# Two stacked passes in place of three for the last 83 rows of a split-fp32 first layer

## The chip, the cores and the metric

The kernel runs on one core of one Trainium2 chip. The metric is device time in microseconds (us). Three runs of the kernel before gave 491.8, 495.07 and 495.02 us, median 495.02.

## The reference, cut to what matters

A recommender's product-interaction network, batch 1024, 26 categorical fields with embeddings of 64 values, 13 dense features:

```
z     = embeddings of the 26 fields                       (1024, 1664)
inner = all 325 products of two different embeddings      (1024, 325)
x     = concat(dense 13, z 1664, inner 325)               (1024, 2002)
h     = relu(x @ w1 + b1)                                 w1 (2002, 2002)
out   = sigmoid(h @ w2 + b2)                              (1024, 1)
```

Everything is fp32.

## The kernel before, in words

**Arithmetic.** The big product `x @ w1` is made of three products of rounded parts: `x_hi*w_hi + x_hi*w_lo + x_lo*w_hi`, where `hi` is the value rounded to the matmul's short fp32 form (float32r) and `lo` the remainder. The contraction runs over 2002 rows plus one row of ones for `b1`. It is cut into slices of 128 rows: slices k = 0 to 12 are z, and the "tail" (325 pair products, 13 dense values, the one) has 339 rows: slices 13 and 14 are full, slice 15 has 83 rows.

**Steps and turns.** The batch has 8 tiles of 128 samples, worked on in pairs; the 2002 columns of w1 are taken in two halves of 1002 (`CW` cuts a half in 502 and 500). A pair of tiles by a half is a *step*, so there are 8 steps, n = 0 to 7. A *turn* is one slice k of one step (in step 0 the two tiles take slices 0 to 10 one after the other, 11 turns each). In a turn of a full pair TensorE does 12 matmuls of about 500 columns: for each of the four accumulators (two tiles by two column groups, one PSUM bank each, `acc[0]` to `acc[3]`) one with each of the three part products. In slices 0 to 14 the four accumulators first get their two `x_hi` products (L361, L362), and then all four the `x_lo` product (L345). In slice 15, the last, an accumulator gets all three before the next one starts, so the accumulators are finished one after another, three matmuls apart.

**The second layer.** When an accumulator of step n is finished, VectorE reads it (`second_layer`, L552: relu, times w2, summed). The first matmul of step n+1 into the same bank (slice 0) waits for that reading (`acc_read`, L357). VectorE calls `second_layer` in the last turn of a step, ahead of everything else it does in that turn (L563).

**The w stream.** SyncE loads each slice of w (128 x 1002 values, 501 KB) into one of 4 buffers `w_raw` (slice 15 by three transfers: 69 rows, 13 rows and the bias row, L228 to L230). ScalarE rounds it into `w_hi` (L396), VectorE makes `w_lo` (L474). Both keep 6 buffers and do, in turn u, the slice of turn u+4.

**The x side.** GpSimd gathers the embeddings of the 8 tiles by 208 indirect DMAs. TensorE transposes them ("T" events, L297), ScalarE and VectorE split them into `x_hi`, `x_lo` and pack them as operands of the pair products ("O" events, L495, L497 on VectorE). "G" events are the pair products of a tile (8 groups of 4 matmuls, L312), whose results ScalarE reads for even groups and VectorE for odd ones (L425, L509). "R" (L520 to L526, VectorE) transposes the pair products and makes the tail rows by 25 small sums; "X" transposes the tail on TensorE (L322, three transposes), and ScalarE and VectorE split it (L432, L532).

**Order.** All engines follow one list, written by hand: `PLAN` gives for each tile the turn after which each event comes; decimals under .5 put it ahead of the w slice of that turn on ScalarE and VectorE, .5 and over behind it. Every engine is strictly in order. In PLAN, among others: T of tile 2's last batch at 26.9 (right behind slice 15 of step 0), O of tile 3 at 42 (slice 15 of step 1), G of tile 4 at 58.5, of tile 5 at 74.5 and of tile 6 at 90.5 (right behind slice 15 of steps 2, 3, 4), R of tile 6 at 91.5 and X at 92.5, X of tile 7 at 105.5 (right ahead of slice 15 of step 5). Steps 6 and 7 have no events.

Of the kernel before, what the change touches and what calls it, by code (L numbers as in the profile page):

```python
# [5 lines left out]
def product_interaction_mlp_kernel(nc, x_dense, x_sparse, emb, w1, b1, w2, b2, out):  # L6
# [13 lines left out]
    fp32 = mybir.dt.float32  # L20
# [6 lines left out]
    P = 128  # L27
# [9 lines left out]
    KT = FP + TT  # L37
    LAST = TAIL - (TT - 1) * P
# [26 lines left out]
    for n in range(1, STEPS):  # L65
# [26 lines left out]
            (23.2, 8)]  # L92
    plan = [(int(10 * u + 0.5), t, "TOGRX".index(kind), q, kind)
# [31 lines left out]

    with ExitStack() as ctx:
# [18 lines left out]
        x_lo = sb("x_lo", [P, XS, KT, P], f32r)  # L145
# [4 lines left out]
        tail = sb("tail", [P, TT * P], fp32)  # L150
# [33 lines left out]
        tail_done = sem("tail_done")  # L184
        w_hi_done = sem("w_hi_done")
# [24 lines left out]
        def raw_count(m):  # L210

            return 16 * sum(3 if TURN[i][1] == KT - 1 else 1 for i in range(m % RAW, m + 1, RAW))

        @block.sync
        def _(sp):
            sp.dma_start(idx[:], x_sparse.rearrange("(t p) f -> p t f", p=P)).then_inc(idx_in, 16)

            def load_piece(m):
                k, h = TURN[m][1], TURN[m][0] % HALVES
                cols, slot = slice(h * HSTEP, h * HSTEP + HW), m % RAW  # L220
                if m >= RAW:
                    sp.wait_ge(w_lo_done, m - RAW + 1)
                if k < KT - 1:
                    r = DENSE + P * k
                    sp.dma_start(w_raw[:, slot, :], w1[r:r + P, cols]).then_inc(w_in[slot], 16)
                else:
                    n = PAIRS - (TT - 1) * P
                    sp.dma_start(w_raw[0:n, slot, :], w1[HID - n:HID, cols]).then_inc(w_in[slot], 16)  # L228
                    sp.dma_start(w_raw[n:n + DENSE, slot, :], w1[0:DENSE, cols]).then_inc(w_in[slot], 16)
                    sp.dma_start(w_raw[n + DENSE:LAST, slot, :],  # L230
                                 b1[cols].unsqueeze(0)).then_inc(w_in[slot], 16)
# [42 lines left out]
        def _(pe):  # L274
# [43 lines left out]
            def transpose_tail(t):  # L318
                pe.wait_ge(tail_done, t + 1)
                bank_free(("X", t, 0))  # L320
                for j in range(TT):
                    last = nc.tensor.transpose(bank(("X", t, 0))[:, P * j:P * (j + 1)],  # L322
                                               tail[:, P * j:P * (j + 1)], ident[:])
                last.then_inc(transposed, 1)

            def multiply(m):
# [3 lines left out]
                rows = LAST if k == KT - 1 else P  # L330
# [7 lines left out]
                def chunk(c, t):  # L338
                    j = GROUP * c + t % GROUP
                    cols = slice(sum(CW[:c]), sum(CW[:c + 1]))  # L340
                    return j, acc[j][:, 0:CW[c]], w_hi[0:rows, slot, cols], w_lo[0:rows, slot, cols]

                def low_part(c, t):
                    j, o, wh, _ = chunk(c, t)
                    last = nc.tensor.matmul(o, x_lo[0:rows, t % XS, k, :], wh, start=False,  # L345
                                            stop=k == KT - 1)
                    if k == KT - 1 and j < len(acc) - 1:
                        last.then_inc(acc_made, 1)
                    return last

                pe.wait_ge(w_hi_done, m + 1)
                pe.wait_ge(w_lo_done, m + 1)
                for c in range(2):
                    for t in tiles:
# [5 lines left out]
                        hi = x_hi[0:rows, t % XS, k, :]  # L360
                        nc.tensor.matmul(o, hi, wh, start=k == 0, stop=False)  # L361
                        nc.tensor.matmul(o, hi, wl, start=False, stop=False)  # L362
                        if k == KT - 1:
                            last = low_part(c, t)
                if k < KT - 1:
                    for c in range(2):
                        for t in tiles:
                            if c == 0:
                                wait_x(x_lo_done, t)
                            last = low_part(c, t)  # L370
# [18 lines left out]
        def _(act):  # L389
            def split_piece(m):  # L390
                slot = m % SPL
                rows = LAST if TURN[m][1] == KT - 1 else P
# [37 lines left out]
            def high_tail(t):  # L430
                act.wait_ge(transposed, count("TX", ("X", t, 0)))
                nc.scalar.copy(x_hi[:, t % XS, FP:KT, :].rearrange("p k b -> p (k b)"),  # L432
                               bank(("X", t, 0))[:, 0:TT * P]).then_inc(x_hi_done, 1)
# [19 lines left out]
        def _(dve):  # L453
# [11 lines left out]
            nc.vector.memset(tail[:, TAIL:TT * P], 0.0)  # L465
            nc.vector.memset(tail[:, TAIL - 1:TAIL], 1.0)
# [3 lines left out]
            def split_piece(m):  # L470
                slot = m % SPL
                rows = LAST if TURN[m][1] == KT - 1 else P
                dve.wait_ge(w_hi_done, m + 1)
                nc.vector.tensor_tensor(w_lo[0:rows, slot, :], w_raw[0:rows, m % RAW, :],  # L474
# [39 lines left out]
            def make_tail(t):  # L514
# [6 lines left out]
                nc.vector.tensor_copy(tail[:, PAIRS:PAIRS + DENSE], dense[:, t, :])  # L521
                dve.wait_ge(turned, t + 1)
                for i in range(FIELDS - 1):
                    last = nc.vector.tensor_tensor(tail[:, row_of(i):row_of(i + 1)],  # L524
                                                   square[:, i, i + 1:FIELDS],
                                                   square[:, i + 1:FIELDS, i], ALU.add)  # L526
                last.then_inc(tail_done, 1)

            def low_tail(t):
                flat = "p k b -> p (k b)"  # L530
                dve.wait_ge(x_hi_done, count("TX", ("X", t, 0)))
                nc.vector.tensor_tensor(x_lo[:, t % XS, FP:KT, :].rearrange(flat),  # L532
                                        bank(("X", t, 0))[:, 0:TT * P],
                                        x_hi[:, t % XS, FP:KT, :].rearrange(flat),
                                        ALU.subtract).then_inc(x_lo_done, 1)
# [63 lines left out]
```

## Time and profile before

| | |
|---|---|
| median of 3 runs | 495.02 us |
| the profiled execution | 494.88 us |
| its span | 493.1 us |
| mean granted TensorE clock | 0.958 |
| TensorE busy | 95% of the span |
| VectorE, ScalarE, GpSimd busy | 66%, 51%, 49% |

Names of engines in the rows: PE is TensorE's matmul unit and PEld its weight load, DVE VectorE, ACT ScalarE, POOL GpSimd, SP SyncE. A matmul's start is exact, its duration is modelled and overlaps the next one's start, so that the price of a matmul is the distance between two starts. Lines of a timeline are merged where an engine repeats an instruction (x4 is four of them).

### The profile page before, as it was taken

The numbers are of one execution on the slowest core, as the hardware profiler recorded it, in microseconds if no ns is written. First come the engines' busy times: TensorE is split into PE (matmuls) and PEld (weight loads), VectorE is DVE, ScalarE is ACT, GpSimd is POOL, SyncE is SP. The second block draws the span as 40 slices with busy tenths as digits, with TensorE's granted clock in tenths as the row PEclk, the third lists the DMA queues.
The fourth block names the chain that finished last, engine by engine and source line by source line (L and its number), as shares of the span: only waits on it lengthen the run. The fifth ranks groups of instructions, "written<-read, shape, count | busy, mean of one in ns | idle before, by whom it ended". The sixth has DMA issues, their size and how long they took to land.

```text
span 493.1 us, 6190 instructions
## 1 busy us (share of the span) xinstructions
PE 466.8 (95%) x2113; PEld 399.5 (81%) x2113; DVE 324.4 (66%) x724; ACT 251.2 (51%) x438; POOL 240.9 (49%) x215
## 2 busy tenths in 40 slices
PE   8677989899999999999999999999999999999996
PEld 8566967887888889888978898889788878888884
DVE  3285598578756894798478767876976694436422
ACT  2365558538452864385437643774476433333311
POOL 5787788787778787788778877000000000000000
PEclk9797789779989999998999999999999999999999
DMA  6886648645756776477656756563446347556500
GB/s 157 230 269 179 162 105 230 176 104 111 189 113 187 174 205 170 112 187 212 150 110 161 243 138 156 148 210 93 133 162 185 94 154 242 171 166 204 154 5 0
DMA packets 28751, 78.29 MB, mean 159 GB/s; under 512 B 7696, under 2 KB 7704, under 8 KB 28720
## 3 DMA queue, kind: packets, MB, share of 16 engines
q1 hardware_dynamic: 22064, 71.07, 46.5%
q0 software_dynamic: 6656, 6.83, 11.8%
q8 instruction: 17, 0.28, 0.2%
q14 instruction: 14, 0.11, 0.1%
HBM read 77.87 MB, written 0.00 MB: 158 GB/s over the span
## 4 chain that ended last, share of the span: by engine, by line
PE 71%; POOL 17%; issue 6%; DVE 4%; DMA 1%; ACT 0%; ACTq 0%
PE acc L361 20%; PE acc L362 20%; PE acc L345 20%; POOL z L267 17%; PE side L312 9%; PE side L297 2%; DVE tail L524 1%; DVE square L520 1%; DVE gram L509 1%; DMA z<-in_L_rec_emb_tables_dram,idx 1%; DVE weighed L552 1%; PE side L322 1%; DMA idx<-in_r_x_sparse_dram 1%; ACT L449 0%; DVE w_lo L474 0%
## 5 line engine op out<-in xcount | busy, mean ns | idle before, releaser
L267 POOL DMA_INDIRECT z<-in_L_rec_emb_tables_dram,idx x208 | 239.9, 1153 | 66.4 <-issue 62.8
L361 PE MATMUL acc<-w_hi,x_hi 128*128 128x502 f32 (+3 forms) x512 | 209.0, 408 | 1.4 <-ACT x_hi L401 1.3
L362 PE MATMUL acc<-w_lo,x_hi 128*128 128x502 f32 (+3 forms) x512 | 203.9, 398 | 0.0
L474 DVE TENSOR_TENSOR w_lo<-w_raw,w_hi 128x1002 fp32r<-128x1002 f32 (+1 forms) x139 | 164.5, 1201 | 48.9 <-ACT w_hi L396 47.8
L396 ACT CAST w_hi<-w_raw 128x1002 fp32r<-128x1002 f32 (+1 forms) x139 | 140.7, 1032 | 56.5 <-PE acc L345 47.1
L345 PE MATMUL acc<-w_hi,x_lo 128*128 128x502 f32 (+3 forms) x512 | 145.4, 395 | 0.0
L361 PEld LDWEIGHTS acc<-w_hi,x_hi 128*128 128x128 f32 (+1 forms) x512 | 99.6, 195 | 21.3 <-issue 2.1
L345 PEld LDWEIGHTS acc<-w_hi,x_lo 128*128 128x128 f32 (+1 forms) x512 | 98.9, 193 | 20.6
L362 PEld LDWEIGHTS acc<-w_lo,x_hi 128*128 128x128 f32 (+1 forms) x512 | 99.3, 194 | 18.4
L312 PEld LDWEIGHTS side<-pair_v,pair_u 128*128 128x128 f32 x256 | 67.6, 347 | 3.5 <-issue 2.5
L312 PE MATMUL side<-pair_v,pair_u 128*128 128x104 f32 x256 | 66.6, 439 | 2.2 <-DVE pair_v L497 2.0
L509 DVE COPY gram<-side 32x104 f32<-32x104 f32 x128 | 33.5, 262 | 51.7 <-PE side L312 50.4
L425 ACT COPY gram<-side 32x104 f32<-32x104 f32 x128 | 30.6, 239 | 70.0 <-PE side L312 68.9
L401 ACT CAST x_hi<-side 128x512 fp32r<-128x512 f32 (+2 forms) x32 | 16.2, 507 | 74.0 <-PE side L297 74.0
L481 DVE TENSOR_TENSOR x_lo<-side,x_hi 128x512 fp32r<-128x512 f32 (+2 forms) x32 | 18.8, 589 | 38.5 <-ACT x_hi L401 38.3
L412 ACT ACTIVATE pair_v<-x_hi 64x512 fp32r<-64x512 f32 (+2 forms) x64 | 35.1, 549 | 0.4
L413 ACT CAST pair_u<-x_hi 64x512 fp32r<-64x512 f32 (+2 forms) x64 | 33.5, 524 | 0.0
L552 DVE SCALAR_TENSOR_TENSOR weighed<-acc,w2b 128x502 f32<-128x502 f32 (+1 forms) x32 | 20.5, 677 | 16.7 <-PE acc L345 16.6
L297 PE MATMUL side<-ident,z 128*128 128x128 f32 x104 | 17.7, 289 | 11.8 <-DMA z<-in_L_rec_emb_tables_dram,idx 11.8
L495 DVE CAST pair_u<-x_lo 64x512 fp32r<-64x512 f32 (+2 forms) x64 | 27.8, 434 | 1.4
L297 PEld LDWEIGHTS side<-ident,z 128*128 128x128 f32 x104 | 13.6, 149 | 16.5 <-DMA z<-in_L_rec_emb_tables_dram,idx 13.2
L497 DVE CAST pair_v<-x_hi 64x512 fp32r<-64x512 f32 (+2 forms) x64 | 26.5, 414 | 0.0
(33 smaller groups left out, 114.1 us busy)
## 6 DMA issues: line engine op xcount, KB each, us to landing
w_raw<-in_L_rec_w_dram SPq DMA_DIRECT2D x131, 501.0 KB, 4.4
z<-in_L_rec_emb_tables_dram,idx POOLq DMA_INDIRECT x208, 4.1
w_raw<-in_L_rec_w_dram SPq DMA_DIRECT2D x8, 270.1 KB
w2b<-in_L_rec_w_dram SPq DMA_DIRECT2D x1, 501.0 KB, 7.4
w2b<-in_L_rec_w_dram SPq DMA_DIRECT2D x1, 500.0 KB, 9.2
w_raw<-in_L_rec_w_dram SPq DMA_DIRECT2D x8, 50.9 KB
w_raw<-in_L_rec_b_dram SPq DMA_DIRECT2D x8, 3.9 KB
idx<-in_r_x_sparse_dram SPq DMA_DIRECT2D x1, 104.0 KB, 2.6
```

Of the source, the lines that this page charges most:

```text
L267: pool.indirect_dma_start(out=z[:, t % 2, K * f:K * (f + 1)], out_offset=None, in_=emb_rows, in_offset=bass.IndirectOffsetOnAxis(ap=idx[:, ...
L297: last = nc.tensor.transpose(bank(("T", t, q))[:, P * j:P * (j + 1)], z[:, t % 2, P * (first + j):P * (first + j + 1)], ident[:])
L312: last = nc.tensor.matmul(bank(("G", t, q))[0:SIDES * QUAD, wide * g:wide * (g + 1)], pair_u[:, :, :, b].rearrange("p s f -> p (s f)"), pa ...
L345: last = nc.tensor.matmul(o, x_lo[0:rows, t % XS, k, :], wh, start=False, stop=k == KT - 1)
L361: nc.tensor.matmul(o, hi, wh, start=k == 0, stop=False)
L362: nc.tensor.matmul(o, hi, wl, start=False, stop=False)
L396: nc.scalar.copy(w_hi[0:rows, slot, :], w_raw[0:rows, m % RAW, :]).then_inc(w_hi_done, 1)
L412: nc.scalar.mul(pair_v[0:K, f, :], high, 0.5)
L413: last = nc.scalar.copy(pair_u[0:K, :, f, :].rearrange("p s f b -> p f s b"), high.rearrange("p f (s b) -> p f s b", s=SIDES))
L425: last = nc.scalar.copy(gram[rows, at, :], of.rearrange("p (m j) -> p m j", m=GB)[:, :, FIELDS * s:FIELDS * (s + 1)])
L474: nc.vector.tensor_tensor(w_lo[0:rows, slot, :], w_raw[0:rows, m % RAW, :], w_hi[0:rows, slot, :], ALU.subtract).then_inc(w_lo_done, 1)
L509: last = nc.vector.tensor_copy(gram[rows, at, :], of.rearrange("p (m j) -> p m j", m=GB)[:, :, FIELDS * s:FIELDS * (s + 1)])
```

## The change

The 83 rows of slice 15 need three products, 249 rows in all. The change stacks them into two slices: slice 15 (`FIRST_K`) holds 45 rows of `x_hi` against `w_lo` and the 83 rows of `x_hi` against `w_hi` (128 rows); slice 16 (`SECOND_K`) holds the other 38 rows of `x_hi` against `w_lo` and the 83 rows of `x_lo` against `w_hi` (121 rows). Each of the two is one matmul for an accumulator, so a step ends with 4 + 4 matmuls where it ended with 12. A step now has 17 turns, and the kernel 147 where it had 139.

Copies of rows are needed. On the w side the tail rows are loaded twice by DMA (4 + 6 transfers for 3), ScalarE rounds both slices whole, and VectorE overwrites the first 45 and 38 rows of `w_hi` by the remainder. On the x side VectorE copies columns of `tail` (two copies behind the sums, with a wait on its own semaphore `tail_step`; one of the 25 sums is cut in two at column 256), TensorE transposes four pieces for three, ScalarE copies four, and `low_tail` is two subtractions, a wait and a copy for one subtraction. `place` moves PLAN's events so that each stays behind the same slice of the same step; slice 16 has no events, so events behind slice 15 now stand between slices 15 and 16.

```diff
+    FIRST_K = FP + TT - 1
+    SECOND_K = FIRST_K + 1
+    KT = SECOND_K + 1
+    COUNTED = [m for m in range(TURNS) if TURN[m][1] != SECOND_K]
+    def place(u):
+        return u if u < 0 else COUNTED[int(u)] + u - int(u)
+    def rest_rows(k):
+        pairs, w_pairs = REST - DENSE - 1, HID - (REST - DENSE - 1)
+        if k == FIRST_K:
+            yield 0, w_pairs, MORE
+            at = MORE
+        else:
+            yield 0, w_pairs + MORE, pairs - MORE
+            yield pairs - MORE, 0, DENSE
+            yield pairs - MORE + DENSE, None, 1
+            at = OTHER
+        yield at, w_pairs, pairs
+        yield at + pairs, 0, DENSE
+        yield at + pairs + DENSE, None, 1
...
-                for j in range(TT):
+                for j, at in enumerate([P * j for j in range(TT)] + [BASE + MORE]):
...
+                if k >= FIRST_K:
+                    for c in range(2):
+                        for t in tiles:
+                            j, o, w, _ = chunk(c, t)
+                            x = x_hi[:, t % XS, k, :] if k == FIRST_K else x_lo[0:LAST, t % XS, FIRST_K, :]
+                            last = nc.tensor.matmul(o, x, w[0:rows_of(k)], start=False, stop=k == SECOND_K)
+                            if k == SECOND_K and j < len(acc) - 1:
+                                last.then_inc(acc_made, 1)
+                    last.then_inc(w_used, 1)
+                    return
...
+                rows = {FIRST_K: MORE, SECOND_K: OTHER}.get(k, P)
+                low = w_lo if k < FIRST_K else w_hi
...
-                last.then_inc(tail_done, 1)
+                last.then_inc(tail_step, 1)
+                dve.wait_ge(tail_step, t + 1)
+                nc.vector.tensor_copy(tail[:, BASE - MORE:BASE], tail[:, BASE:BASE + MORE])
+                nc.vector.tensor_copy(tail[:, BASE + REST:BASE + 2 * REST],
+                                      tail[:, BASE:BASE + REST]).then_inc(tail_done, 1)
...
+                nc.vector.tensor_tensor(x_lo[:, t % XS, FIRST_K, :], bank(("X", t, 0))[:, TT * P:(TT + 1) * P],
+                                        x_hi[:, t % XS, SECOND_K, :], ALU.subtract).then_inc(rest_low, 1)
+                dve.wait_ge(rest_low, t + 1)
+                nc.vector.tensor_copy(x_lo[0:OTHER, t % XS, FIRST_K, :],
+                                      x_hi[0:OTHER, t % XS, SECOND_K, :]).then_inc(x_lo_done, 1)
```

## Rows read from the trace of the kernel before

**Rows 1.** The page's part 1: busy time, share of the span, instructions.

```profile
PE 466.8 (95%) x2113; PEld 399.5 (81%) x2113; DVE 324.4 (66%) x724; ACT 251.2 (51%) x438; POOL 240.9 (49%) x215
```

**Rows 2.** The page's part 2: granted TensorE clock in 40 slices, in tenths.

```profile
PEclk9797789779989999998999999999999999999999
```

**Rows 3.** Waits, whole span: who waited for whom, us in total, times, longest.

```profile
PE side L297 <- DMA z<-in_L_rec_emb_tables_dram,idx: 11.8, 4, 6.3
PE side L322 <- DVE tail L524: 4.7, 4, 1.7
ACT w_hi L396 <- PE acc L345: 47.1, 29, 1.8
ACT w_hi L396 <- DMA w_raw<-in_L_rec_w_dram: 7.5, 6, 3.4
```

**Rows 4.** Groups by line and shape: shapes, count, busy us, mean ns, idle before.

```profile
L474 DVE TENSOR_TENSOR w_lo<-w_raw,w_hi 128x1002 fp32r<-128x1002 f32 x131 | 155.1, 1201 | 44.5 <-ACT w_hi L396 43.5
L396 ACT CAST w_hi<-w_raw 128x1002 fp32r<-128x1002 f32 x131 | 132.7, 1032 | 52.5 <-PE acc L345 43.7 <-DMA w_raw<-in_L_rec_w_dram 7.5
```

**Rows 5.** Timeline of SyncE in step 7: start us, us, what is issued.

```profile
463.45 0.26 SPq L228 DMA_DIRECT2D w_raw<-in_L_rec_w_dram  x1
```

**Rows 6.** Timeline, end of step 6 and start of step 7.

```profile
441.72 0.40 PE L361 MATMUL acc<-w_hi,x_hi 83*128 83x502 f32 x1
...
442.18 0.40 PE L345 MATMUL acc<-w_hi,x_lo 83*128 83x502 f32 x1
...
442.62 0.68 DVE L552 SCALAR_TENSOR_TENSOR weighed<-acc,w2b 128x502 f32<-128x502 f32 x1 [3.84 <-PE acc L345]
...
443.22 0.08 DVE L552 DVE_READ_ACCUMULATOR weighed<-acc,w2b 128x1 f32 x1
...
446.32 1.05 PE L345 MATMUL acc<-w_hi,x_lo 128*128 128x502 f32 x4
```

**Rows 7.** Timeline, end of step 5 and start of step 6.

```profile
396.86 0.69 DVE L524 TENSOR_TENSOR tail<-square 128x8 f32<-128x8 f32 x8
...
397.61 0.55 PE L322 MATMUL side<-ident,tail 128*128 128x128 f32 x3 [1.10 <-DVE tail L524]
...
398.19 0.48 ACT L432 CAST x_hi<-side 128x384 fp32r<-128x384 f32 x1 [5.17 <-PE side L322]
...
399.78 0.68 DVE L552 SCALAR_TENSOR_TENSOR weighed<-acc,w2b 128x502 f32<-128x502 f32 x1
...
402.56 0.60 PE L345 MATMUL acc<-w_hi,x_lo 128*128 128x502 f32 x2
```

**Rows 8.** Timeline, end of step 1 and start of step 2.

```profile
174.55 1.04 ACT L396 CAST w_hi<-w_raw 128x1002 fp32r<-128x1002 f32 x1
...
176.35 1.07 PE L345 MATMUL acc<-w_hi,x_lo 128*128 128x502 f32 x4
```

**Rows 9.** Timeline, end of step 2 and start of step 3.

```profile
227.23 0.27 DVE L497 CAST pair_v<-x_hi 64x256 fp32r<-64x256 f32 x1
...
227.74 2.13 PE L312 MATMUL side<-pair_v,pair_u 128*128 128x104 f32 x8
...
232.94 1.25 PE L345 MATMUL acc<-w_hi,x_lo 128*128 128x502 f32 x4
```

**Rows 10.** Timeline, end of step 0 and start of step 1.

```profile
115.09 0.94 POOL L267 DMA_INDIRECT z<-in_L_rec_emb_tables_dram,idx  x1 [0.30 <-issue]
...
121.47 1.06 PE L345 MATMUL acc<-w_hi,x_lo 128*128 128x502 f32 x4
```

**Rows 11.** Timeline, end of step 4 to tile 6's tail in step 5.

```profile
344.90 0.45 PE L361 MATMUL acc<-w_hi,x_hi 128*128 128x502 f32 x1
...
345.13 1.09 DVE L509 COPY gram<-side 32x104 f32<-32x104 f32 x4
...
346.78 1.07 PE L345 MATMUL acc<-w_hi,x_lo 128*128 128x502 f32 x4
...
351.67 0.55 PE L322 MATMUL side<-ident,tail 128*128 128x128 f32 x3 [0.77 <-DVE tail L524]
```

More of the change, by code:

```diff
@@ L92, in product_interaction_mlp_kernel @@
             (23.2, 8)]
+    COUNTED = [m for m in range(TURNS) if TURN[m][1] != SECOND_K]
+    def place(u):
+        return u if u < 0 else COUNTED[int(u)] + u - int(u)
+    PLAN = [tuple([place(u) for u in places] for places in tile_plan) for tile_plan in PLAN]
+    WARM = [(place(u), n) for u, n in WARM]
     plan = [(int(10 * u + 0.5), t, "TOGRX".index(kind), q, kind)
@@ L210, in raw_count @@
         def raw_count(m):
-            return 16 * sum(3 if TURN[i][1] == KT - 1 else 1 for i in range(m % RAW, m + 1, RAW))
+            return 16 * sum(len(list(rest_rows(TURN[i][1]))) if TURN[i][1] >= FIRST_K else 1
+                            for i in range(m % RAW, m + 1, RAW))
         @block.sync
@@ L226, in load_piece @@
                 else:
[L227 to L231, printed above, removed]
+                    for at, row, n in rest_rows(k):
+                        of = b1[cols].unsqueeze(0) if row is None else w1[row:row + n, cols]
+                        sp.dma_start(w_raw[at:at + n, slot, :], of).then_inc(w_in[slot], 16)
             for m in range(LEAD):
@@ L340, in chunk @@
                     cols = slice(sum(CW[:c]), sum(CW[:c + 1]))
[L341 to L349, printed above, removed]
+                    return j, acc[j][:, 0:CW[c]], w_hi[:, slot, cols], w_lo[:, slot, cols]
                 pe.wait_ge(w_hi_done, m + 1)
                 pe.wait_ge(w_lo_done, m + 1)
+                if k >= FIRST_K:
[8 more added lines that the diff above has]
+                    return
                 for c in range(2):
@@ L359, in multiply @@
                             wait_x(x_hi_done, t)
-                        hi = x_hi[0:rows, t % XS, k, :]
+                        hi = x_hi[:, t % XS, k, :]
                         nc.tensor.matmul(o, hi, wh, start=k == 0, stop=False)
                         nc.tensor.matmul(o, hi, wl, start=False, stop=False)
[L363 to L370, printed above, removed]
+                for c in range(2):
+                    for t in tiles:
+                        if c == 0:
+                            wait_x(x_lo_done, t)
+                        j, o, wh, wl = chunk(c, t)
+                        last = nc.tensor.matmul(o, x_lo[:, t % XS, k, :], wh, start=False, stop=False)
                 last.then_inc(w_used, 1)
@@ L391, in split_piece @@
                 slot = m % SPL
-                rows = LAST if TURN[m][1] == KT - 1 else P
+                rows = rows_of(TURN[m][1])
                 act.wait_ge(w_in[m % RAW], raw_count(m))
```

53 lines of the change are left out of this document (33 added, 20 removed).

## The prediction

> **What bounds the kernel now.** I began with busy time: TensorE is busy 95% of the span, VectorE 66% and ScalarE 51% [rows 1]. So a matmul removed should shorten the run, unless what stands around it waits for another engine. Then the waits [rows 3]: TensorE waited 11.8 us for gathered embeddings, four times, all by 113.4 us, and 4.7 us for tails made by VectorE, four times. It never waited for a slice of w (no such row), and ScalarE, which rounds w, waits mostly for TensorE to free a buffer (47.1 us) and little for the transfers (7.5 us). Last, timelines of the seven places where one step ends and the next begins [rows 6 to 11], since the change works there. What to look for in them is who finishes last: TensorE with the 12 matmuls of slice 15, or VectorE with the four second-layer readings that free the accumulators.
>
> The quiet end, step 6 to 7 [rows 6], gives the prices. Slice 15 starts at 441.72, its third matmul at 442.18: 0.23 us for a matmul. The first accumulator's last matmul starts at 442.18, VectorE reads it at 442.62: 0.44 later. One reading is 0.68 us long (442.62 to the end of 443.22 + 0.08), and readings that don't wait start 0.60 apart (the second of step 5 starts at 399.78 [rows 7], behind one that started at 399.18, by the same row's distance of 442.62 to 443.22). The low products of the next slice 0, behind its 8 high ones, start at 446.32. Now three matmuls (0.69) lie between two finished accumulators, so VectorE's 0.60 keeps up, and each bank is free long before slice 0 wants it.
>
> **The change, part by part.** *Matmuls removed*: 4 for each step, 32 x 0.23 = 7.4 us, all on TensorE's path. This is the only gain.
>
> *The readings are no longer covered.* In slice 16 an accumulator gets one matmul, so all four finish within 0.92 us, but VectorE still needs 0.60 for each, and the next slice 0 wants the banks at once. Let f be the start of slice 15 and D the start of the first reading. Slice 16 starts at f + 0.92, the first accumulator can be read at D = f + 1.36. The fourth is free at D + 3 x 0.60 + 0.68; TensorE goes on some 0.06 later (the tail's last sum ends at 396.86 + 0.69 = 397.55, its waiter starts at 397.61 [rows 7]) and does two matmuls, the first with its weight load uncovered, which I take at 0.34 in place of 0.23 (an estimate; not below 0.23). The low products of slice 0 then start at E = D + 1.80 + 0.68 + 0.06 + 0.57 = D + 3.11. In the quiet case that is f + 4.47, against f + 4.60 now. So of the 0.92 us saved 0.8 comes back as a wait: gain 0.1 for step 6. At the end of step 7 nothing follows but the readings: the fourth starts at f + 1.36 + 1.80 = f + 3.16 where it now starts one matmul slot of the same pattern at about f + 2.94: loss 0.2.
>
> *At the other ends VectorE comes later still*, since slice 16's turn carries the readings, and VectorE now first does everything that belongs to slice 15's turn: the split of w for four turns on (1.2 us [rows 4], 1.1 from start to start), and the events that PLAN puts behind slice 15. In the kernel before, the readings came ahead of both.
> - Step 1 to 2 [rows 8]: tile 3's O goes ahead, then the split, whose w_hi ScalarE only starts at 174.55, behind its own O. It ends at 175.59, VectorE's split takes 1.12 more, D = 176.7, E = 179.8. Now the low products start at 176.35. Loss 3.5 us.
> - Step 0 to 1 [rows 10]: T of tile 2 waits for its last gather, issued at 115.09; the T of the batch before waited until 3.4 us behind its last issue, which would be 118.5, and I take 119.2 (it was there by 119.4). ScalarE and VectorE must split it (0.8 us to its x_lo's start, then 0.35) ahead of the readings: D = 120.4, E = 123.5, against 121.47. Loss 2.0. The early arrival of TensorE there is lost in the wait for the gather.
> - Step 2 to 3 [rows 9]: G of tile 4 needs tile 4's last packed operand, ready at 227.50. It has been covered by slice 15; with 4 matmuls only, TensorE arrives at 225.9 and waits 1.6 us. G takes 1.94, slice 16 starts at 229.5; VectorE reads its half of G (from 0.23 behind, 1.12) before the second layer: D = 230.9, E = 234.0 against 232.94. Loss 1.0 us; of it the kernel before has some already, since its eight high products there took 3.26 us (229.68 to 232.94) in place of 1.88, at the lower clock.
> - Steps 3 to 4 and 4 to 5 [rows 11]: let g be the end of G, 344.90 now. VectorE reads G from g + 0.23, 1.12 long, D = g + 1.35, E = g + 4.46 against g + 1.88 now; g itself comes 1.82 earlier. Loss 0.75 each.
> - After step 4 the tail of tile 6 follows. VectorE has it ready at g + 6.7 now (TensorE waits 0.77 for it, until 351.67). It gains the readings (2.4), one split (1.15) and the tail's copies (0.45) behind g: g + 10.7, less the 1.82 is 2.2 later than now. So the loss there is 2.2 in all, 1.5 beyond the 0.75.
> - Step 5 to 6 [rows 7]: the tail of tile 7 is 0.45 later, X 0.08 longer, ScalarE starts its copy 0.58 behind X as now, ending at 399.3 (one piece longer, 0.1), and VectorE must finish `low_tail` (three instructions, 0.95) and a split (1.1) before the readings: D = 401.4, E = 404.5 against 402.56. Loss 1.95.
>
> *The tail.* One more sum (0.10 from start to start), a wait on its own semaphore and two copies: 0.45 us, between 0.3 (three starts 0.1 apart) and 0.7 (three instructions of 0.2 in full). Of the four tails that TensorE waits for, tile 0's is swallowed by later waits for gathers, tiles 6's and 7's are counted above, tile 4's adds 0.45. Fourth transpose and longer copy: 0.08 x 5 = 0.4 where no other wait follows. If the cover of the other four tails went (3 us and more of it), 0.45 each.
>
> *Costed at nothing*: 8 splits more on ScalarE (8 x 1.03) and VectorE (8 x 1.2) away from the ends, since ScalarE is stopped by TensorE's buffers [rows 3]; their cover is six buffers of w, of which two short turns use up two in 1.8 us and not one in 2.7. SyncE issues 7 transfers more for a step at about 0.3 us [rows 5], 2.1 us, with the next slices queued behind them; bytes grow by 8 x 166 rows x 4008 = 5.3 MB. If this cover is gone a step loses up to 2 us.
>
> **Sum**: 2.0 + 3.5 + 1.0 + 0.75 + 2.2 + 1.95 - 0.1 + 0.2 + 0.45 + 0.4 = 12.3 us, with the removed matmuls inside. The profiled execution took 494.88 (span 493.1 and 1.8 around it), 0.14 below the median of 495.02. 494.9 + 12.3 = 507.2, so 507.
>
> **The rivals.**
> - *A, matmuls count, the drain does not* (faster). If the fourth accumulator were free by the time slice 0 asks, 2.3 us behind slice 16's start, the gain stands: 7.4 less 0.5 for transposes and 1.4 for three tails: 5.5 us, 489.5. For it: 95% busy, and no wait on a reading in any row now. Against it: four readings at 0.60 behind 0.44 end at 2.9. It decides at a reading of 0.45 us; no row shows one. 5%.
> - *B, VectorE keeps up.* The drain costs what it does at the quiet end and the gain is used up, but VectorE and ScalarE run ahead enough that nothing queued before the readings matters. Then the seven ends give about zero, the tails and transposes 1.9, the last readings 0.2: 497, up to 500 with one late end. For it: VectorE is idle a third of the time. Against it: G and X reach VectorE from TensorE in the same place of the order, so it can't run ahead of them. 14%.
> - *C, the stalls cost clock.* The forecast's stalls of 1 to 4 us come on top of dips. The granted clock falls to 6 or 7 tenths in slices where TensorE has waited, and stands at 9 where it hasn't [rows 2]; in rows 9 a whole slice went at the lower level, twelve matmuls at 0.42 for 0.23, 2.3 us. Three dips more are 7 us: 514. Against it: the tail waits of 0.8 to 1.2 us at 252, 351 and 397 us show no dip. 11%. The Trainium skill, page "TensorE: Matmul & The Clock Gate", section "A second HAM failure mode: psum-queue depth-cycling", describes a kernel whose TensorE pauses briefly between groups while cycling through PSUM banks and whose clock then swings between two levels; by that rule every step end would dip, 8 x 2.3 = 18 us, some 525.
>
> **How the numbers follow.** The forecast, slower by the late readings, has 70%; A 5%, B 14%, C 11%. 507 is the forecast's. The terms at the ends are differences of queues and can be off by 0.5 each, those of steps 1 and 4 by 1.5: the forecast's own range is 502 to 512. The range for 8 in 10 takes in C's 514 and the upper edge of B: 499.5 to 514.5. About 1% is what these runs can tell from no change, 490 to 500. Faster 5% (A), same 13% (B, nearly whole), slower 82%.
>
> **What would show it.** In the profile after: a row of TensorE's L361-like matmul of slice 0 waiting for VectorE's second-layer line, some 20 to 28 times, 10 us or more in total, with the longest at step 1 to 2 (3 to 4 us); second-layer rows 0.60 apart at every end; 480 of the wide matmuls as before and 64 in the two new slices. In the quiet step 6, the distance from slice 15 to the next low products near 4.5 us. A wait of TensorE for the packed operands at step 2 to 3 of 1.6 us. Tail waits grown by 0.45 and at tile 6 by more. It would be wrong if no wait on the second layer shows, if the wait is there but TensorE's idle time stays under 5 us, or if rows name w_lo or the w transfers as TensorE's releaser.

## The result and the profile after

The changed kernel took 526.31 us (median of 10 runs, 523.14 to 528.65), the kernel before 492.23 (10 runs, 491.19 to 495.07): ratio 1.0671, 95% interval 1.0636 to 1.0706. It is slower by 34.1 us, where 12.3 was forecast. The forecast of 507 (range to 514.5) started from 495.0, the median of three runs, and ten runs give 492.2, so that it misses by 21.8 us of loss and not by the 19.3 between 526.3 and 507. The profiled execution of after took 524.91 us, span 523.1, against 494.88 before, so the two traces differ by 30.0 us (the trace of before is one of its longer executions, that of after one of its shorter).

The page of after: busy time by engine, and the granted clock in 40 slices.

```profile
PE 470.5 (90%) x2089; PEld 398.5 (76%) x2089; DVE 338.3 (65%) x772; ACT 258.9 (49%) x446; POOL 235.5 (45%) x215
...
PEclk9898689699999789996999978999799999999999
```

TensorE executes 24 instructions fewer (32 matmuls less, 8 transposes more) and is busy 90% in place of 95% [rows 1]: 30 more us of span, and 3.7 more of busy time, since more matmuls ran at the lower clock. The mean granted clock fell from 0.958 to 0.931.

Waits of after, whole span (who waited for whom, us in total, times, longest):

```profile
ACT w_hi L436 <- PE acc L410: 36.8, 23, 2.5
...
ACT w_hi L436 <- DMA w_raw<-in_L_rec_b_dram: 26.4, 8, 5.4
...
PE acc L403 <- DVE weighed L607: 10.4, 2, 9.5
ACT w_hi L436 <- DMA w_raw<-in_L_rec_w_dram: 9.6, 6, 3.6
PE side L353 <- issue: 9.6, 2, 5.3
...
PE side L363 <- DVE tail L577: 5.9, 4, 2.4
PE acc L403 <- ACT w_hi L436: 4.0, 5, 1.9
```

The row that names the b_dram transfer has no counterpart of size in rows 3: ScalarE waits 26.4 us for tail slices of w. The row names the bias transfer, which is issued last; ScalarE waits for all transfers of the slice together. The next, TensorE waiting for a second-layer reading (10.4 us), is the forecast's wait, but nearly all of it in one place, 9.5 us. The row of L353 is 9.6 us of TensorE ahead of pair products, in two places (242.0 and 299.9 us), where ScalarE and VectorE made the operands in the queue behind a wait for slice 16 (4.6 us of ScalarE each time).

Groups of after, by line and shape, show which slice ScalarE waits for. The idle time is behind the bar, with its releaser.

```profile
L436 ACT CAST w_hi<-w_raw 121x1002 fp32r<-121x1002 f32 x8 | 8.3, 1033 | 24.4 <-DMA w_raw<-in_L_rec_b_dram 24.4
```

It is slice 16, of 121 rows. The timelines of SyncE and ScalarE in after, ahead of the end of step 1 (start us, us, what):

```profile
154.47 1.01 SPq L272 DMA_DIRECT2D w_raw<-in_L_rec_w_dram  x3
155.52 0.25 SPq L272 DMA_DIRECT2D w_raw<-in_L_rec_b_dram  x1
...
157.56 0.25 SPq L272 DMA_DIRECT2D w_raw<-in_L_rec_b_dram  x1
```

```profile
163.22 1.03 ACT L436 CAST w_hi<-w_raw 128x1002 fp32r<-128x1002 f32 x1 [1.73 <-DMA w_raw<-in_L_rec_b_dram]
169.68 1.04 ACT L436 CAST w_hi<-w_raw 121x1002 fp32r<-121x1002 f32 x1 [5.43 <-DMA w_raw<-in_L_rec_b_dram]
170.62 0.52 ACT L452 ACTIVATE pair_v<-x_hi 64x384 fp32r<-64x384 f32 x1
```

All ten transfers of slices 15 and 16 were issued by 157.8. Slice 15 was there 7.7 us behind its last issue, slice 16 12.1 us. ScalarE, in strict order, stands still for 5.4 us, and tile 3's operands, queued behind, start at 170.6. What follows on TensorE and VectorE:

```profile
170.75 1.20 DVE L516 TENSOR_TENSOR w_hi<-w_raw,w_hi 38x1002 fp32r<-38x1002 f32 x1 [5.27 <-ACT w_hi L436]
...
172.31 1.07 PE L390 MATMUL acc<-w_hi,x_lo 121*128 121x502 f32 x4
...
181.90 0.68 DVE L607 SCALAR_TENSOR_TENSOR weighed<-acc,w2b 128x502 f32<-128x502 f32 x1
...
182.84 0.76 PE L403 MATMUL acc<-w_hi,x_hi 128*128 128x502 f32 x1 [9.46 <-DVE weighed L607]
```

Slice 16 ends at about 173.2, and slice 0 of the next step starts at 182.84. VectorE stood still with ScalarE until 170.75, then had four splits of w, the operands of tile 3 and two splits of z ahead of the readings, and reached them at 181.90. The forecast had this queue, with tile 3's operands and one split late, and gave it 3.5 us.

The quiet end of step 6, to be read beside rows 6:

```profile
471.77 1.08 PE L390 MATMUL acc<-w_hi,x_hi 128*128 128x502 f32 x4
...
473.12 0.68 DVE L607 SCALAR_TENSOR_TENSOR weighed<-acc,w2b 128x502 f32<-128x502 f32 x1 [1.57 <-PE acc L390]
...
474.07 0.47 PE L403 MATMUL acc<-w_hi,x_hi 128*128 128x502 f32 x1 [0.31 <-ACT w_hi L436]
...
475.06 0.49 PE L403 MATMUL acc<-w_hi,x_hi 128*128 128x500 f32 x1
...
475.66 0.49 PE L403 MATMUL acc<-w_hi,x_hi 128*128 128x500 f32 x1
...
476.22 1.07 PE L410 MATMUL acc<-w_hi,x_lo 128*128 128x502 f32 x4
```

The first reading is 1.35 us behind slice 15's start (forecast 1.36), the low products of slice 0 4.45 behind it (forecast 4.47; 4.60 before). The releaser named in the third line is ScalarE's w_hi, but the slice that this turn needs was split four turns earlier (the code's order); what had just come is the first accumulator's reading, ended at 473.8. The third and fourth accumulators start 0.60 apart, VectorE's pace.

Where the time went, by end of a step: how much later than before, relative to the end before it, the low products of the next slice 0 start (at the last end, the last reading). Columns: the forecast; the changed kernel; and the changed kernel with one edit, the first experiment below. The tails between two ends are in the second of them.

```
                        forecast   after   64 + 5 rows
step 0 to 1                2.0      1.2       1.2
1 to 2                     3.5      8.8       4.3
2 to 3                     1.0      6.7       2.9
3 to 4 (tile 4's tail)     1.2      9.3       2.4
4 to 5                     0.75     2.0       2.1
5 to 6 (tiles 6, 7)        3.45     2.2       2.2
6 to 7                    -0.1     -0.2      -0.2
last readings              0.2      0.1       0.1
sum                       12.0     30.1      15.0
```

The forecast's 0.4 for transposes stands outside the table; measured, they are in it. The difference between the last two columns is 15.2 us at the ends of steps 1, 2 and 3 and nothing elsewhere.

### The profile page after: what moved, and what is told of

It is laid out like the page before. It is cut to its first block, busy times and chain, and to the rows that moved or that the text cites. A ratio compares the mean times of both kernels' runs of the same rounds, so it can differ in the third digit from the quotient of the medians.

```text
span 523.1 us, 6270 instructions
## 1 busy us (share of the span) xinstructions
PE 470.5 (90%) x2089; PEld 398.5 (76%) x2089; DVE 338.3 (65%) x772; ACT 258.9 (49%) x446; POOL 235.5 (45%) x215
## 4 chain that ended last, share of the span: by engine, by line
PE 53%; POOL 16%; issue 9%; DMA 8%; DVE 7%; ACT 6%; SPq 2%; ACTq 0%; DVEq 0%
POOL z L308 16%; PE acc L403 15%; PE acc L404 14%; PE acc L410 14%; PE side L353 9%; DMA w_raw<-in_L_rec_b_dram 6%; ACT w_hi L436 3%; DVE tail L571 2%; SPq L272 2%; DVE w_lo L516 2%; DVE square L562 1%; ACT pair_u L453 1%; ACT pair_v L452 1%; PE side L338 1%; DVE weighed L607 1%
## 5 line engine op out<-in xcount | busy, mean ns | idle before, releaser
L308 POOL DMA_INDIRECT z<-in_L_rec_emb_tables_dram,idx x208 | 234.5, 1128 | 72.8 <-issue 62.8
L403 PE MATMUL acc<-w_hi,x_hi 128*128 128x502 f32 x480 | 200.4, 417 | 16.0 <-DVE weighed L607 10.4
L404 PE MATMUL acc<-w_lo,x_hi 128*128 128x502 f32 x480 | 193.9, 404 | 0.0
L436 ACT CAST w_hi<-w_raw 128x1002 fp32r<-128x1002 f32 (+1 forms) x147 | 148.2, 1032 | 74.0 <-PE acc L410 36.8
L516 DVE TENSOR_TENSOR w_lo<-w_raw,w_hi 128x1002 fp32r<-128x1002 f32 x131 | 154.6, 1201 | 39.5 <-ACT w_hi L436 38.4
L410 PE MATMUL acc<-w_hi,x_lo 128*128 128x502 f32 x480 | 133.8, 398 | 0.0
L403 PEld LDWEIGHTS acc<-w_hi,x_hi 128*128 128x128 f32 x480 | 95.8, 199 | 39.8 <-issue 11.7
L410 PEld LDWEIGHTS acc<-w_hi,x_lo 128*128 128x128 f32 x480 | 93.6, 195 | 19.7
L404 PEld LDWEIGHTS acc<-w_lo,x_hi 128*128 128x128 f32 x480 | 95.3, 198 | 16.9
L353 PEld LDWEIGHTS side<-pair_v,pair_u 128*128 128x128 f32 x256 | 67.7, 347 | 12.1 <-issue 11.1
L353 PE MATMUL side<-pair_v,pair_u 128*128 128x104 f32 x256 | 67.0, 440 | 10.0 <-issue 9.6
L516 DVE TENSOR_TENSOR w_hi<-w_raw,w_hi 45x1002 fp32r<-45x1002 f32 (+1 forms) x16 | 19.1, 1194 | 29.3 <-ACT w_hi L436 29.3
L338 PE MATMUL side<-ident,z 128*128 128x128 f32 x104 | 17.4, 285 | 13.4 <-DMA z<-in_L_rec_emb_tables_dram,idx 13.4
L338 PEld LDWEIGHTS side<-ident,z 128*128 128x128 f32 x104 | 13.3, 146 | 18.5 <-DMA z<-in_L_rec_emb_tables_dram,idx 15.3
```

Source lines behind the costliest of these rows:

```text
L308: pool.indirect_dma_start(out=z[:, t % 2, K * f:K * (f + 1)], out_offset=None, in_=emb_rows, in_offset=bass.IndirectOffsetOnAxis(ap=idx[:, ...
L338: last = nc.tensor.transpose(bank(("T", t, q))[:, P * j:P * (j + 1)], z[:, t % 2, P * (first + j):P * (first + j + 1)], ident[:])
L353: last = nc.tensor.matmul(bank(("G", t, q))[0:SIDES * QUAD, wide * g:wide * (g + 1)], pair_u[:, :, :, b].rearrange("p s f -> p (s f)"), pa ...
L410: last = nc.tensor.matmul(o, x_lo[:, t % XS, k, :], wh, start=False, stop=False)
L436: nc.scalar.copy(w_hi[0:rows, slot, :], w_raw[0:rows, m % RAW, :]).then_inc(w_hi_done, 1)
L516: nc.vector.tensor_tensor(low[0:rows, slot, :], w_raw[0:rows, m % RAW, :], w_hi[0:rows, slot, :], ALU.subtract).then_inc(w_lo_done, 1)
```

## The experiments

The kernel before was run again beside each group of experiments, with medians of 491.6 (1 to 4), 492.7 (5 to 8), 493.2 (9 and 10) and 491.8 us (11 and 12). The ratios below are to these, so that they are the surer measure between groups.

**1 and 2. The late slice.** Theory 1: a transfer of 69 rows runs on few of the 16 DMA engines. Theory 2: the number of transfers or the bytes. The edit in both kernels, with (64, 5) in the first and (46, 23) in the second:

```diff
+    def pieces(k):
+        for at, row, n in rest_rows(k):
+            for p in ((64, 5) if n == 69 else (n,)):
+                yield at, row, p
+                at, row = at + p, row and row + p
...
-                    for at, row, n in rest_rows(k):
+                    for at, row, n in pieces(k):
```

> The changed kernel (526.3 us), with its one edit: each transfer of 69 rows of w is cut into one of 64 and one of 5 rows. Theory 1, few DMA engines: 69 rows = 3 x 23 are moved by three of the sixteen DMA engines only, 23 rows on each, and two such transfers behind each other make slice 16 late (ScalarE waited 26.4 us for it). Then the waits of ScalarE for the bias transfer, issued last, fall from 26.4 us to under 5, and what is left is the forecast's late readings: 502 to 510 us. Theory 2, the number of transfers or their bytes is the cost: there are now 12 for 10 in a step, so 526 to 530.

> The changed kernel, with each transfer of 69 rows cut into one of 46 and one of 23 rows: as many transfers as with 64 and 5. Theory 1: 46 rows go to two DMA engines and 23 (a prime) to one, so one engine carries 46 rows where it carried 23, and each slice is later by about as much again (5 to 7 us): 545 to 570 us. Theory 2: the same time as with 64 and 5.

Measured: 509.19 us with 64 and 5 (ratio to before 1.0361, interval 1.0314 to 1.0407) and 563.86 with 46 and 23 (ratio 1.1474, 1.1411 to 1.1537; two runs), both inside the ranges of theory 1. The same number of transfers and bytes, and 55 us between them. Theory 2 falls. ScalarE's waits for transfers, first with 64 and 5, where no row names the bias any more, then with 46 and 23:

```profile
ACT w_hi L442 <- PE acc L416: 42.1, 25, 2.5
...
ACT w_hi L442 <- DMA w_raw<-in_L_rec_w_dram: 10.9, 7, 3.8
```

```profile
ACT w_hi L442 <- DMA w_raw<-in_L_rec_b_dram: 84.7, 15, 8.3
...
ACT w_hi L442 <- DMA w_raw<-in_L_rec_w_dram: 13.9, 14, 3.8
```

The busy share of the DMA engines says how many worked. Step 7 has no gathers, and its last two slices are the last transfers of w. Stretches of after (columns: stretch, its length, PE, PEld, DVE, ACT, POOL busy with counts, clock, DMA share, GB/s); the last transfer is issued by 498.0:

```profile
498.00:501.00 3.00, 3.00 (x14) 2.45 (x13) 1.47 (x2) 1.03 (x1) 0.00 (x0) 1.00 0.27 88
501.00:504.60 3.60, 3.60 (x17) 3.02 (x16) 1.67 (x2) 1.03 (x1) 0.00 (x0) 1.00 0.16 64
504.60:508.00 3.40, 3.40 (x16) 2.81 (x15) 1.20 (x1) 1.03 (x1) 0.00 (x0) 1.00 0.00 0
```

and of the kernel with 64 and 5 rows, last issue by 483.7:

```profile
483.00:486.00 3.00, 3.00 (x15) 2.48 (x14) 1.46 (x2) 1.03 (x1) 0.00 (x0) 1.00 0.37 111
486.00:489.60 3.60, 3.60 (x18) 2.99 (x17) 1.60 (x2) 1.03 (x2) 0.00 (x0) 1.00 0.02 5
```

A share of 0.16 is 2.6 engines of 16, and it lasts until ScalarE gets the slice at 504.69, nearly 7 us behind the last issue. With 64 and 5 the engines are at rest by 486 or so. The Trainium skill, page "DMA: Bandwidth & Descriptors", section "Why a DMA increments its semaphore by 16 and not by 1", says that a transfer uses the largest number of engines up to 16 that divides its rows, from the lowest engine on: 69 = 3 x 23 gives 3, 64 gives 16, 46 gives 2 and 23 gives 1. The three times stand in that order (509, 526, 564), and the trace's 0.16, in a stretch at whose end the last packets run out, agrees with 3 of 16 (0.19).

**3. Uncovered readings alone, in the kernel before.** Slice 15 in the order of all the other slices; nothing else:

```diff
-                        if k == KT - 1:
-                            last = low_part(c, t)
-                if k < KT - 1:
-                    for c in range(2):
-                        for t in tiles:
-                            if c == 0:
-                                wait_x(x_lo_done, t)
-                            last = low_part(c, t)
+                for c in range(2):
+                    for t in tiles:
+                        if c == 0:
+                            wait_x(x_lo_done, t)
+                        last = low_part(c, t)
```

> The kernel before (492.2 us), with slice 15's matmuls in the order of all other slices: 8 high ones, then the 4 low ones, so that the four accumulators are finished one matmul apart in place of three. No transfer and no split is changed. The forecast's theory, uncovered readings: at the two quiet ends and at steps 0, 1 and 5 the next slice 0 waits 0.5 to 0.8 us more, nothing where the pair products follow, the last readings end 1.1 later: 3.8 us in all, 495 to 497. Rival: the readings cost nothing, 492.

Measured: 496.78 us, ratio 1.0119 (1.0084 to 1.0153), 5.2 us. The readings have their price with not one transfer, split or matmul changed. The quiet end of step 6 of this kernel:

```profile
443.57 1.08 PE L345 MATMUL acc<-w_hi,x_lo 83*128 83x502 f32 x4
444.00 0.68 DVE L549 SCALAR_TENSOR_TENSOR weighed<-acc,w2b 128x502 f32<-128x502 f32 x1 [5.21 <-PE acc L345]
...
444.95 0.47 PE L361 MATMUL acc<-w_hi,x_hi 128*128 128x502 f32 x1 [0.30 <-DVE weighed L549]
...
447.10 1.07 PE L345 MATMUL acc<-w_hi,x_lo 128*128 128x502 f32 x4
```

Slice 15 starts at 441.73, the low products of slice 0 5.37 behind (5.39 by the prediction's prices: 1.84 to the first accumulator's last matmul, 0.44 to its reading, 3.11 from there; before 4.60). The last readings end 1.1 us later, as expected.

**4. Both repaired.** 64 and 5 rows, and the slices of a step in the order 0 to 13, 15, 16, 14, so that slice 14, an accumulator getting its three matmuls in a row, ends the step:

```diff
+    SLICES = list(range(FIRST_K - 1)) + [FIRST_K, SECOND_K, FIRST_K - 1]
...
+                        if k == FIRST_K - 1:
+                            last = nc.tensor.matmul(o, x_lo[:, t % XS, k, :], wh, start=False, stop=True)
+                            if j < len(acc) - 1:
+                                last.then_inc(acc_made, 1)
```

> The changed kernel with 64 and 5 rows, and slice order 0 to 13, 15, 16, 14: a step now ends with slice 14, an accumulator getting its three matmuls in a row, so that the readings are covered as before the change. If late transfers and late readings are all that went wrong: 32 matmuls less, 7.4 us, tails and transposes 2 us back, 486 to 489 us, under both kernels. If the 8 more splits, the bytes or the seven more transfers have a price of their own, 492 to 500.

Measured: 495.83 us, ratio 1.0102 (1.0065 to 1.0138). The edit is worth 13.4 us beside experiment 1, so the forecast's main term is real; by the expectation it should have been 20 or more (509.2 less 486 to 489). It does two things at once: it gives the readings their cover of three matmuls, and it puts the events that stood between slices 15 and 16 behind the last slice and its readings again. No run separates the two in the changed kernel; experiment 3 has the cover alone. The sum of the repaired parts is 4 us above the kernel before, not 4 under it. Two of its waits of TensorE (total, times, longest), and the longest of them:

```profile
PE side L370 <- DVE tail L586: 8.1, 4, 3.3
...
PE acc L408 <- DVE weighed L616: 1.3, 1, 1.3
...
395.39 1.11 PE L370 MATMUL side<-ident,tail 128*128 128x128 f32 x4 [3.27 <-DVE tail L586]
```

TensorE waits 8.1 us for tails, 4.7 before [rows 3]: it arrives at X of tile 7 behind four matmuls where it had twelve. Its trace is of its shortest execution, 0.5 us under that of before, and tells where time is lost: one end, that of step 5, loses 4.9 us, and all the others together gain 5.4. At that end the waits for the tails of tiles 6 and 7 are 2.8 us longer (1.4 and 3.3 for 0.8 and 1.1), and eleven matmuls at 0.42 us right behind them, with a granted clock of 0.50, are 2.1 more.

**5 and 6. What slice 16 and the tail's steps cost when the readings are covered.** In 5, ScalarE, VectorE and SyncE treat 16 rows of 8 columns of slice 16. In 6 the copies are gone:

```diff
-                last.then_inc(tail_step, 1)
-                dve.wait_ge(tail_step, t + 1)
-                nc.vector.tensor_copy(tail[:, BASE - MORE:BASE], tail[:, BASE:BASE + MORE])
-                nc.vector.tensor_copy(tail[:, BASE + REST:BASE + 2 * REST],
-                                      tail[:, BASE:BASE + REST]).then_inc(tail_done, 1)
+                last.then_inc(tail_done, 1)
```

> The kernel with order 0 to 13, 15, 16, 14 and 64 + 5 rows (495.8 us), where slice 16 of w is neither loaded nor split but for 16 rows of 8 columns; TensorE multiplies it as before, with what stands in the buffer, so that the output is not the reference's. It takes away 8 splits on ScalarE (8.3 us) and VectorE (9.6 us), 4 MB of transfers and 48 transfers. Theory, the additional slice has a price of its own: 488 to 491. Rival, its work lies in idle time and the price is that of the tail's steps and of TensorE's arrival: 494 to 496.

> The same kernel (495.8 us) with the two copies behind the tail's sums, their wait, and the wait and copy at the end of low_tail left out on VectorE, so that columns of the stacked operand are not filled and the output is not the reference's. TensorE waited 8.1 us for tails in the kernel with the new order, 4.7 us in the kernel before. Theory, the tail's longer chain is on the path: its part of 0.45 for each of the 3 or 4 tails waited for goes, and a little more where the readings follow: 492 to 494. Rival, the additional slice is the price: 495 to 496.

Measured: 493.34 (ratio 1.003, 1.0 to 1.0059) and 493.44 (1.0012, 0.999 to 1.0033), against 1.0102 for experiment 4. Neither theory stands alone: each takes away some 2.5 us of the median (3.5 and 4.4 by the ratios), the first above its 488 to 491, the second within its range. If they can be added, which no run tests, they are most of the 7.4 us that the missing matmuls should give.

**7. The kernel before, its 69 rows cut.**

```diff
-                    sp.dma_start(w_raw[0:n, slot, :], w1[HID - n:HID, cols]).then_inc(w_in[slot], 16)
+                    for a0, a1 in ((0, 64), (64, n)):
+                        sp.dma_start(w_raw[a0:a1, slot, :], w1[HID - n + a0:HID - n + a1, cols]).then_inc(w_in[slot], 16)
```

> The kernel before (491.6 us) with its transfer of 69 rows cut into 64 and 5. Slice 15 is one slice there and ScalarE waited 0.5 us for its bias row, once. Theory: late by three engines too, but hidden behind four buffers: 491 to 492. Rival, it costs there too: under 489.

Measured: 491.79, ratio 0.9995 (0.9958 to 1.0032). The same slow transfer stood in the kernel before, hidden, and its trace showed 0.5 us of waiting for it, once. It can be seen in step 7, behind the last issue at 464.4 (columns as above):

```profile
465.50:468.50 3.00, 3.00 (x15) 2.50 (x14) 1.40 (x2) 1.03 (x1) 0.00 (x0) 1.00 0.19 65
```

The share is that of three engines of 16. The transfers are over by 470, and ScalarE starts on slice 15 at 472.11, when TensorE has freed a buffer.

**8. New order, 69 rows uncut.** The edit of 4 without `pieces`.

> The changed kernel (526.3 us) with only the order of slices changed to 0 to 13, 15, 16, 14, the 69 rows uncut. If late transfers and late readings are separate prices: 526.3 - 13.4 (509.2 less 495.8) = 513. If the late slice does its harm mostly through the order of work behind it, at any place of the step, between 508 and 518 as well; if the covered readings leave room for it, 500 to 505.

Measured: 509.29, ratio 1.0355 (1.0311 to 1.0398), 4 under the 513 of separate prices, within the 508 to 518 of the second case, above the 500 to 505 of the third. With experiments 1 and 4 it makes a square: 526.3 as changed, 509.2 with the transfer cut, 509.3 with the readings covered, 495.8 with both. The late slice costs 17.1 or 13.5 us, the late readings 17.0 or 13.4, and 3.6 us are common to both. By the ratios the four prices are 15.3, 12.5, 15.6 and 12.7 us and the common part is 2.8, which is within the intervals; that VectorE and ScalarE queue both behind one another would explain it and is not shown.

**9 and 10. The tails waited for.** In PLAN, on the kernel of 4 and on the kernel before:

```diff
-         [58.5, 58.5, 59.5, 59.5, 60.5, 60.5, 61.5, 61.5], [62.5], [63.5]),
+         [58.5, 58.5, 59.5, 59.5, 60.5, 60.5, 61.5, 61.5], [62.5], [64.5]),
...
-         [87.5, 87.5, 88.5, 88.5, 89.5, 89.5, 90.5, 90.5], [91.5], [92.5]),
+         [87.5, 87.5, 88.5, 88.5, 89.5, 89.5, 90.5, 90.5], [91.5], [93.5]),
...
-         [100.6, 100.6, 101.6, 101.6, 102.6, 102.6, 103.6, 103.6], [104.5], [105.5]),
+         [100.6, 100.6, 101.6, 101.6, 102.6, 102.6, 103.6, 103.6], [104.5], [106.5]),
```

> The kernel with order 0 to 13, 15, 16, 14 and 64 + 5 rows (495.8 us), with the X events of tiles 4, 6 and 7 one turn later in PLAN (64.5, 93.5, 106.5 for 63.5, 92.5, 105.5). Its profile shows TensorE waiting 1.6, 1.4 and 3.3 us for those three tails. Theory, the gain of the 32 matmuls is eaten by TensorE's earlier arrival at these tails: 489 to 491, under the kernel before. Rival, the waits only move to what follows (a w slice, a bank, a clock dip): 494 to 496.

> The kernel before (492.2 us) with the same three X events one turn later; TensorE waits 1.2, 0.8 and 1.1 us for these tails there. If the waits just vanish: 489 to 490. If they are made up elsewhere: 491 to 493. The difference between this kernel and the one with new order and later X is what the stacked passes are worth when their costs are covered: 7.4 less some 2 us of tails and transposes by the forecast's prices, if slice 16's work is free, and none if not.

Measured: 492.37 for the stacked kernel (ratio 0.9974, 0.9942 to 1.0007), 488.36 for the kernel before (0.9891, 0.9857 to 0.9926). The first is between its theory (489 to 491) and its rival, the second just under the 489 of waits that vanish. With the same plan the stacked kernel is 4.0 us slower than the unstacked one, where the expectation had some 5 us faster. Its waits of TensorE for readings and tails:

```profile
PE acc L408 <- DVE weighed L616: 5.4, 2, 2.9
...
PE side L370 <- DVE tail L586: 2.1, 1, 2.1
```

The three waits for tails are gone. Of the 5.4 us for readings, 2.5 stand at the end of step 5 and take their place. The other 2.9 stand at the end of step 1, ahead of the first event moved (1.3 there in experiment 4), so the edit did not make them. The unstacked kernel gained 4.8 us where its three waits were 3.0. In its trace the ends of steps 0 to 2, ahead of any moved event, come 4.7 us earlier than in the trace of before (8.5 us of waits for gathers in place of 11.8, and no stretch at the lower clock between 120 and 173 us), so the gain can't be put to the three events alone.

**11 and 12. Five events moved.** To the edit of 9 and 10 come O of tile 3 at `[40, 40, 43, 44]` and tile 7's R and X at `[107.5], [109.5]`.

> The kernel with new order, 64 + 5 rows and later X events (492.4 us); its profile still shows TensorE waiting 2.9 us for the readings at step 1 to 2 and 2.5 us at step 5 to 6, where VectorE comes late from other work. Now O of tile 3's last two batches at 43 and 44 for 42 and 43, and tile 7's R and X at 107.5 and 109.5, behind the end of step 5. Theory, the stacked passes' remaining cost is VectorE's place in the order at these two ends: 487 to 489. Rival, a price spread over all turns: 491 to 493.

> The kernel before with the same five events moved. It had no wait for readings there, so the two new moves give nothing: 487 to 489, as with the later X events alone (488.4). With the kernel above it says what two passes for three are worth when both plans are fitted: by the forecast's prices 5 us for the stacked kernel, 483; by the runs so far 0 to 2.

Measured: 487.53 for the stacked kernel (ratio 0.9923, 0.9889 to 0.9956), 490.82 for the kernel before (0.9962, 0.9929 to 0.9995). The stacked kernel's waits for readings and tails are now

```profile
PE side L370 <- DVE tail L586: 2.5, 1, 2.5
...
PE acc L408 <- DVE weighed L616: 1.3, 1, 1.3
```

as expected, and it is the first stacked version that is faster than both kernels of the case. Against the same plan without stacking it gains 2 to 3 us, with intervals that overlap; against experiment 10, which has only the three X events moved, nothing. Experiment 12 is above the 487 to 489 expected. Why it is slower than 10 was not tried. In the two traces, 4.5 us apart at the last reading, 4.4 us are lost by the end of step 1, where only O of tile 3 has moved: TensorE waits 13.5 us for gathers in 12 and 8.5 in 10, and between the ends of steps 0 and 1 the granted clock is 0.94 in 12 and 1.00 in 10. What follows sums to nothing: 2.3 us are lost at the end of step 2, and 2.5 gained at those of steps 4 and 5. So what two passes for three are worth stays open: 4 us lost with the plan of 9 and 10, 2 to 3 gained with that of 11 and 12, and the traces differ by as much in their first two steps, ahead of most of what was moved.

## Why the prediction was right and wrong

**The direction and one mechanism were right.** The uncovered readings are on the path, at the price that was worked out for the quiet end (4.45 us for 4.47, the last reading 3.14 behind slice 15's start for 3.16), and show alone in experiment 3. With the transfer repaired the changed kernel takes 509.2 us, which looks close to the 507 forecast, but it is 17.6 over the kernel before of its group, for 12.3; between the traces its ends sum to 15.0 for 12.0.

**The step that failed is the one costed at nothing.** The prediction put the transfers of slices 15 and 16 behind the cover of buffers, with bytes and issue time as their whole price and "up to 2 us" for a step if the cover went. It priced what SyncE does (0.3 us each) and not how long a transfer of 69 rows runs. The new slice 16 has such a transfer right behind slice 15's, and the second ends 12 us behind its issue. That is 17.1 us of the result (526.3 less 509.2; 15.3 by the ratios), of 21.8 by which the loss misses its forecast (34.1 for 12.3). It sits at three ends, where other work is queued behind it: 24.8 us there in after, 9.6 with the transfer cut, 5.7 forecast. The 2 us for a step at most were 4.5, 3.8 and 6.9 at these three. The buffers' cover, 7.5 us of ScalarE's waits against 47.1 [rows 3], was a true reading of the kernel before, but of one such transfer in a step, 16 turns apart.

**Terms that were mis-sized.** With 64 and 5 rows the end of step 2 lost 2.9 for 1.0, that of step 3 2.4 for 1.2, that of step 4 2.1 for 0.75. At each of these TensorE then ran five to nine matmuls at 0.42 us (238 to 240, 299 to 302 and 356 to 360 us; granted clock 0.50), the lower level, where the kernel before has eight at one end (230 us) and the forecast had the full clock at all three. The end of step 1 lost 4.3 for 3.5, with seven such matmuls. The two tails and readings of step 5 were taken for 3.45 and cost 2.2. The end of step 0 cost 1.2 for 2.0. The tail's copies were taken at 0.45; in after, tile 4's wait grew from 1.17 to 1.51.

**The rivals.** A (489.5, the drain free) fell, by experiment 3. B fell too: VectorE does not run ahead of what is queued before the readings, whose covering is worth 13.4 us. C was right in kind and too large: after has 27 more matmuls at 0.42 for 0.23, 5 us for C's 7, and so has the kernel with 64 and 5 rows. Its dip of twelve matmuls, 2.3 us, was read too large: the one in rows 9 has eight, 1.5 us. The 5 us of slow matmuls are a third of the 15.0 to which the ends of the repaired kernel sum, so its nearness to the forecast's 12.0 is in part luck: the forecast had left the clock to its rival. The Trainium skill, page "TensorE: Matmul & The Clock Gate", section "A second HAM failure mode: psum-queue depth-cycling", describes a clock that swings between two levels where TensorE pauses briefly between groups of matmuls while it cycles through PSUM banks. The trace agrees in part: the granted clock is 0.50 behind four of the seven ends between steps, and at the quiet end, with pauses of 0.3 us, no matmul ran slow. The prediction put a dip at every end at 525, and the time is near that by luck: 27 slow matmuls are 5 us and not 18, and with the transfer and the order repaired the same banks are cycled at 495.8.

**What would show it.** Predicted were 20 to 28 waits for a reading, 10 us or more in all. The profile names 10.4 us in two waits, plus shorter ones put down to ScalarE's w_hi, the wait of several semaphores read by the last that came; the total was met and the count was not. The total was met only with the late slice's help: with 64 and 5 rows the same row is 4.7 us in two waits. The prediction also said that it would be wrong if rows named the w transfers as TensorE's releaser. They name them as ScalarE's, one engine further up, which is where to look.

**The gain.** The missing matmuls give their time where nothing else waits: step 7 of experiment 4 runs from last reading to last reading in 42.7 us for 43.8, and 0.92 was forecast for a step. In a plan fitted to the old turns slice 16's work and the tail's copies took most of the 7.4 us back (experiments 5 and 6), in the trace of experiment 4 at the end of step 5 alone.

## What to carry to other kernels

Before costing an additional transfer at nothing, look at its row count and at how long the ones like it run, not only at who waits for them now: a slow transfer may be hidden once and not twice in a row. Cutting 69 rows into 64 and 5 was worth 17 us in the changed kernel for a few lines, and nothing in the kernel before, where the transfer was hidden. When matmuls are taken from the end of an accumulation, ask who reads the accumulators and at what pace: here 0.60 us for each reading against 0.23 for a matmul, so the last slice of a step should give each accumulator as many matmuls as a reading lasts.

## What the runs showed of the hardware that was not expected

The time that the transfers of these slices took went by the divisors of their row counts and not by their bytes. Slices of w with a 69-row piece were ready 7 to 12 us behind their last issue, while the median transfer of 128 rows in the kernel before took 4.4 us, by part 6 of its page (KB, then median us from issue to landing):

```profile
w_raw<-in_L_rec_w_dram SPq DMA_DIRECT2D x131, 501.0 KB, 4.4
```

While a 69-row transfer ran, the DMA share was 0.16 to 0.19 of 16 engines. With 46 and 23 rows in place of 64 and 5, the same bytes in as many transfers, the kernel took 564 us in place of 509.
